# Writing out the batch loop, and a straight second copy of the transposed input for the query projection

## What was changed

All ten bodies are written out, so that batch numbers and semaphore values are constants. ScalarE writes the transposed input twice: first in the order in which aux_ps holds it (xq_t), then interleaved (xn_t). The query projection reads xq_t straight and writes straight. The last batch's residual shares x_prep's buffer, which makes room for xq_t.

```diff
         xn_t = sb("xn_t", [P, S])
+        xq_t = sb("xq_t", [P, S])
...
-        x_last = sb("x_last", [P, T, D])
+        x_last = x_prep
...
         q_stored = sem("q_stored")
+        xq_copied = sem("xq_copied")
...
         def bodies(eng, body):
 
-            body(0)
-            body(1)
-            with eng.Fori(2, B - 1) as b:
+            for b in range(B + 2):
                 body(b)
-            body(B - 1)
-            body(B)
-            body(B + 1)
...
             def prep_xn_t(b):
                 act.wait_ge(aux_filled, bank_index(b - 1, "xn_t") + 1)
 
+                nc.scalar.activation(xq_t[:], aux_ps[:], ACT.Identity, bias=beta_c, scale=gamma_c).then_inc(xq_copied, 1)
                 nc.scalar.activation(interleaved(xn_t), aux_ps[:].rearrange("d (t p) -> d t p", t=T), ACT.Identity,
                                      bias=beta_c, scale=gamma_c).then_inc(aux_free, 1)
...
                 elif use == "q":
-                    last = nc.tensor.matmul(aux_ps[:].rearrange("d (t p) -> d t p", t=T), wq_sb[:], interleaved(xn_t), start=True, stop=True)
+                    last = nc.tensor.matmul(aux_ps[:], wq_sb[:], xq_t[:], start=True, stop=True)
```

## What the kernel has to compute

```python
x = L0_attn_x                                  # (8, 512, 128)
xn = layernorm(layernorm(x)) * gamma + beta
q, k, val = xn @ Wq + bq, xn @ Wk + bk, xn @ Wv + bv     # 16 heads of 8
p = pe @ Wpos
AC = einsum("bihd,bjhd->bhij", q + u, k)
BD = relative_shift(einsum("bihd,jhd->bhij", q + v, p))
attn = softmax((AC + BD) / sqrt(128))
x = x + einsum("bhij,bjhd->bihd", attn, val).reshape(b, s, d) @ Wf + bf
h = gelu(einsum("btd,hd->bth", layernorm(x), absmean(W_fc)))
x = x + einsum("bth,dh->btd", layernorm(h) * ln_w + ln_b, absmean(W_proj))
```

## Where the time went without the edit

| what | value |
|---|---|
| time, median of three | 1032.91 us |
| the profiled execution: its time, its span | 1038.85 us, 1037.1 us |
| PE, DVE, ACT, POOL busy | 842.9, 724.3, 654.1, 132.9 us |
| DMA engines: q1's share, bytes moved | 91.1%, 316.32 MB |
| DMA share in 140-260, 260-380, 380-500, 500-620 us | 0.99, 0.95, 0.98, 0.98 |
| chain of waits, largest parts | PE 41%, DMA 24%, DVE 13%, issue 9%, ACT 9% |
| DMA q_rows<-q_split, raw<-raw in that chain | 15%, 7% |
| "issue" in the chain: 140-260, 380-500, 500-620, 860-980 us | 2.5%, 12.2%, 13.4%, 3.4% |
| ACT copy L604, 128x512 f32, mean | 609 ns |
| ACT interleaved copy L573, 128x512 f32, median, x8 | 1352 ns |
| instruction queues q8 and q14 | 0.33 and 0.37 MB |

### Profiler output for the unedited kernel

How to read it: one execution, slowest core, us unless ns; L and a number is a source line. 1 busy time by engine, 2 the same in 40 slices (tenths; PEclk the granted TensorE clock), 3 DMA queues, 4 the chain that set the end, 5 groups by cost and what they waited for, 6 DMA issues and landing times.

```text
span 1037.1 us, 17944 instructions
## 1 busy us (share of the span) xinstructions
PE 842.9 (81%) x4844; PEld 540.1 (52%) x4844; DVE 724.3 (70%) x2101; ACT 654.1 (63%) x1158; POOL 132.9 (13%) x355
## 2 busy tenths in 40 slices
PE   2478877988789878988789878889789897998856
PEld 0354544554456545655456545555456554665535
DVE  5267656876677668678588767777687785777844
ACT  3357656676675657666676757766576675756543
POOL 5101000230101201211011301111012200101000
PEclk9979889999899999999999998999999998999988
DMA  6899999999899999999999999999999998999700
GB/s 128 267 333 325 336 340 346 340 333 334 296 346 315 298 344 316 351 310 327 327 320 337 322 354 302 345 317 325 338 318 340 318 351 299 338 316 349 277 1 21
DMA packets 89010, 316.32 MB, mean 305 GB/s; under 512 B 15729, under 2 KB 17393, under 8 KB 72561
## 3 DMA queue, kind: packets, MB, share of 16 engines
q1 hardware_dynamic: 85968, 314.96, 91.1%
q10 hardware_dynamic: 2976, 0.66, 0.3%
HBM read 165.88 MB, written 149.68 MB: 304 GB/s over the span
## 4 chain that ended last, share of the span: by engine, by line
PE 41%; DMA 24%; DVE 13%; issue 9%; ACT 9%; SPq 3%; DVEq 0%; ACTq 0%; POOL 0%; POOLq 0%
DMA q_rows<-q_split 15%; PE act_ps L1135 10%; PE pv_ps L1153 9%; DMA raw<-raw 7%; PE act_ps L1107 7%; PE ac_ps L1119 5%; ACT raw L604 4%; DVE score L805 3%; PE aux_ps L1038 3%; DVE score L815 2%; SPq L371 2%; PE aux_ps L1026 2%; ACT prob_t L612 2%; DVE stats L722 2%; PE aux_ps L1009 1%
## 5 line engine op out<-in xcount | busy, mean ns | idle before, releaser
L612 ACT ACTIVATE prob_t<-act_ps 128x512 f32<-128x512 f32 x512 | 288.6, 603 | 173.9 <-PE act_ps L1135 165.9
L604 ACT ACTIVATE raw<-act_ps 128x512 f32<-128x512 f32 x512 | 271.5, 609 | 161.4 <-PE act_ps L1107 157.3
L815 DVE TENSOR_SCALAR score<-score,row_max 128x512 f32<-128x512 f32 x512 | 242.9, 494 | 173.6 <-PE ac_ps L1119 133.1
L1135 PE MATMUL act_ps<-ident,score 128*128 128x128 f32 x2048 | 305.8, 284 | 57.0 <-DVE score L815 47.5
L805 DVE CUSTOM_DVE_ANT_0 score<-ac_ps,score 128x512 f32<-128x512 f32 x512 | 340.5, 684 | 11.0 <-DMA score<-raw 11.0
L1135 PEld LDWEIGHTS act_ps<-ident,score 128*128 128x128 f32 x2048 | 248.2, 146 | 168.6 <-issue 100.8
L1119 PE MATMUL ac_ps<-k_rows,q_rows 128*128 128x512 f32 x512 | 239.5, 499 | 18.7 <-DVE row_max L805 18.0
L1107 PE MATMUL act_ps<-pos_rows,q_rows 128*128 128x512 f32 x512 | 171.8, 439 | 56.5 <-DMA q_rows<-q_split 56.3
L1107 PEld LDWEIGHTS act_ps<-pos_rows,q_rows 128*128 128x128 f32 x512 | 95.5, 201 | 141.2 <-issue 85.4
L1153 PE MATMUL pv_ps<-prob_t,v_cols 128*32 128x512 f32 x1024 | 142.7, 633 | 0.8 <-ACT prob_t L612 0.8
L1119 PEld LDWEIGHTS ac_ps<-k_rows,q_rows 128*128 128x128 f32 x512 | 95.9, 198 | 50.2 <-DVE row_max L805 35.4
(11 more groups left out here) (117 smaller groups left out, 565.2 us busy)
## 6 DMA issues: line engine op xcount, KB each, us to landing
raw<-raw SPq DMA_DIRECT2D x256, 513.0 KB, 6.0
score<-raw SPq DMA_DIRECT2D x128, 1024.0 KB, 8.8
q_rows<-q_split SPq DMA_DIRECT2D x128, 128.0 KB, 7.5
q_split<-split SPq DMA_DIRECT2D x32, 256.0 KB, 5.8
k_rows<-k_split SPq DMA_DIRECT2D x256, 32.0 KB, 6.6
k_split<-split SPq DMA_DIRECT2D x16, 256.0 KB, 6.9
x_prep<-L_attn_x SPq DMA_DIRECT2D x8, 256.0 KB, 5.4
x_post<-L_attn_x SPq DMA_DIRECT2D x7, 256.0 KB, 6.6
```

The costliest lines, as they stand in the source:

```text
L604: nc.scalar.activation(raw[:, k % 2, it, 1:ROW], act_ps[it][:], ACT.Copy).then_inc(raw_copied, 1)
L612: nc.scalar.activation(prob_t[:, prob_slot((k - LAG_EXP) % H), jt, :], act_ps[jt][:], ACT.Exp, scale=SCALE).then_inc(exp_done, 1)
L815: nc.vector.tensor_scalar(s, s, row_max[:, c:c + 1], None, ALU.subtract).then_inc(shifted_max, 1)
L1135: last = nc.tensor.transpose(act_ps[jt][:, it * P:(it + 1) * P], score[:, slot, it, jt * P:(jt + 1) * P], ident[:])
```

## Forecast, written ahead of the run

Steady batches were taken as bound by DMA engines busy 0.95 to 0.98 of the time and PE's wait for q_rows at each batch's start. Sum: 1032.9 - 5.5 - 3.4 + 1.0 = 1025.0 us, range 1012 to 1036.

## Measured

New time over old: 0.9936, so faster.

The changed kernel takes 1030.39 us (median of 20 runs, 1021.53 to 1039.75) against 1037.65 us for the kernel before in 20 runs (1031.01 to 1047.39). The ratio is 0.9936, 95% interval 0.9914 to 0.9958: faster by 0.64%, some 6.6 us. Ratios are formed from fast runs alone, so they differ a little from the quotient of the medians. In particular the three runs on which the table of the kernel before rests (1032.91 us) lay at the low end of its 20.

What follows compares the result with a forecast made beforehand.

Steps and rivals of the forecast that it cites:

- The projection's saving: Query projection on PE: two passes of 1080 ns become 592 ns, 0.98 us a batch, half of 6.8 us counted, 3.4 us.
- The cost of the second copy: Extra copy on ScalarE ahead of the old one: about 0.6 us a batch, a quarter of 4.2 us counted, 1.0 us.
- the sharing of one buffer between the last residual and the batch input: x_last sharing x_prep's buffer: costs nothing, since x_prep's last reader is a batch earlier.
- The loop: Batch loop written out: jumps back and register arithmetic go, 1.1 us a batch on the path, 5.5 us over five batches.
- The rival: DMA queues alone set the pace; later q_rows stores and code loading cost 0.7 us a batch, 1038 us; slower: chance 0.13.

## Afterwards

### Why the prediction was right in its total, with all three terms mis-sized

The measured outcome, 0.64% faster, comes mainly from the query projection reading and writing its columns straight. With that one matmul put back to the interleaved order, and all else of the change kept, the kernel took 1038.74 us, a ratio of 1.0027 to the kernel before, against 0.9936 for the whole change. With the straight projection alone, the loop kept and no second copy made (the query columns then stand in another order), the ratio was 0.9958 (0.9926 to 0.9989).

- The total. Forecast were 1025 us, 1012 to 1036, and faster with a chance of 0.75. Measured were 1030.39 us and a ratio of 0.9936. Direction and range held. The forecast gain was 7.9 us and the measured one is 6.6 us; the absolute figure is further off since the forecast started from 1032.91 us, the median of three runs, and 20 runs of the kernel before gave 1037.65 us.
- The projection's saving. The step was: two passes of 1080 ns become two of 592 ns, 0.98 us of PE a batch, and half of it shows, 3.4 us. The durations were right (median 593 ns with the straight projection alone; 697 ns in the changed kernel, where its weight load waits for ScalarE). But passes overlap: from the projection's start to the next matmul's it is 1.78 us before and 0.86 us with the straight projection alone. The half was too low: all of it shows. The step of the pipeline in which the projection runs went from 6.20 to 5.26 us, 0.94 us a batch and 6.6 us in seven, and three pairs of kernels that differ in this alone give 0.62% on average, 6.4 us. With the old projection done four times over, PE was held 38 us longer and the kernel took 38 us longer (29 to 47). The forecast had taken the DMA engines' busy share of 0.95 to 0.98 as the sign that only part of other engines' savings shows. But between the waits at the start of a batch the chain of waits runs through PE, and the projection was on it all seven times.
- The cost of the second copy. The step was: 0.6 us on ScalarE a batch, a quarter of it shows, 1.0 us. The copy takes 0.78 us and puts the next one off by 0.67 us, 4.7 us in seven batches. Its price from three pairs is 0.19%, 2.0 us, with each pair uncertain by 0.4%, so not clear of noise by time; in the traces it makes the projection's step 0.27 us longer, 1.9 us in seven batches. The same sign and twice the size. The mechanism is in the trace: the interleaved write of xn_t still reads the PSUM bank that the projection is about to write, and it used to be done a little before PE came. Of the 0.67 us some 0.4 us is taken up by slack, ahead of the weight load and between it and its matmul, and the rest delays PE. That makes it a threshold and not a fixed share. With the copy written five times xn_t came 3.26 us later a batch, 23 us in all, and the kernel took 39 us longer: PE stood 3.20 us each time, and at six of seven of these stands the granted clock fell from 1.00 to 0.50. This price holds the sharing of one buffer between the last residual and the batch input as well; the prediction put that at nothing, and no run parts it.
- The loop. The step was: 1.1 us a batch, 5.5 us, for jumps back that leave VectorE idle for 5 us and for register arithmetic. This term was over-sized, by 2.9 us if the measured figure is taken as it stands. With the loop written out alone the kernel took 1036.45 us, a ratio of 0.9986 (0.9958 to 1.0013), and the mean of three pairs is 0.25%, 2.6 us, none of them clear of noise by itself. What was seen was real: four idle times of 5 us put down to "issue" on VectorE, 20.8 us in all, went, and 2,287 instructions with them. They lay in the shadow of the wait for q_rows, as the prediction said, and more of them than it allowed: at the turn into batch 4 VectorE now copies at once and then waits 2.55 us for the shifted scores, and PE's wait for q_rows is 3.58 us where it was 4.06 us. With the loop alone written out VectorE's idle time over the whole span was 314.5 us, against 312.8 us before. Comparing batch 1 (116.45 us, written out, without tail work) with the looped batches (120.08 us) misled: in the changed kernel the same batches are 120.17 us long, and with the loop alone written out 119.72 us, so the loop is not what makes them longer than batch 1.
- The rival, that the DMA queues alone set the pace and the kernel ends at 1038 us, is out: added PE time shows in full, and added ScalarE time beyond its slack shows too.
- Side by side: forecast -3.4, +1.0 and -5.5 us for saving, copy and loop, measured -6.4, +2.0 and -2.6 us. The saving and the loop were missed by about 3 us each in opposite directions, and it is by luck that the total held. The copy's figure is confirmed by the step lengths; the loop's rests on three small differences alone, so that the loop is worth something is likely and not shown.

On the two behaviours behind this, the Trainium skill has rules that the traces can be held to. "Runtime: NRT & Kernel Launch", section "Instruction fetch mechanics", says that a taken branch whose target lies outside the current window of instruction memory stalls on a fetch. The traces fit it: the 5 us of idle time on VectorE stand four times, as often as the loop jumps back, and go in every kernel without the jumps, also in the one that keeps the registers; that the time goes into a fetch no run here shows. The same section gives this as a reason to unroll fully; here that was worth about 0.25%, not clear of noise, since the idle time falls into a longer wait. "Advanced Engine Details and Errata", section "Memory Cachelines", says that f32 accesses to SBUF that each go to another 16-byte line, and PSUM accesses that are not contiguous, are slowed. The trace agrees for both sides together: every fourth f32 column read and written takes 1080 ns, straight 592 ns, a factor of 1.82. No run here parts the read from the write.

### What to carry to other kernels

A high busy share of the DMA engines does not say that time on another engine is free: look at which engine the chain of waits runs through in the stretch where the change acts, and price the disputed cost by enlarging it until it stands clear of the scatter. Count what an instruction holds its engine for from its start to the next one's start, since durations overlap: here 0.92 us and not 0.98 us a batch, and 38 us and not 45 us in the enlarged run. Where whole runs scatter by 1%, the length of the one step that the change touches is far steadier: it parted 0.27 us a batch. An idle time of 5 us that recurs at every turn of a loop is worth only what is left of it beyond the longest wait at the same place; look for that wait before counting it. Work on a helper engine ahead of an in-order consumer is nearly free up to the slack there, and can cost more than its own length beyond it, when the consumer's clock falls as it stands.

### What was not expected of the hardware

- Seven stands of 3.2 us, made by writing the second copy five times, cost PE 22.4 us, and almost as much again in clock: at six of them the granted clock went from 1.00 to 0.50, four transposes took 1.06 us in place of 0.60 us, and over the kernel PE was busy 16.5 us longer for the same matmuls (23.1 us against a second trace).
- The straight f32 passes of the projection follow each other after 430 ns when nothing waits, those that read and write every fourth column after 883 to 900 ns, where their durations read 592 and 1080 ns.
- ScalarE copies 128x512 f32 from PSUM in 609 ns with Copy and in 781 ns with Identity with a bias and a scale per partition; written to every fourth column the latter takes 1299 ns.
- A jump back cost VectorE about 5 us each time (4.96 us at batch 4, 5.3 us at most). For PE it can't be told: before the change its weight load for the raw scores has idle time put down to "issue" of up to 5.4 us, after it of up to 1.7 us, but at the same places its matmul waits for q_rows, 4.06 us at batch 4, so the jump and that wait lie on top of each other.
